# Message stage: VectorE's dot and cross products ahead of its one-hot matrix and its addition of sums

### What does this kernel compute?

```python
sh1 = sqrt(3) * edge_vectors / (norm(edge_vectors) + 1e-09)
h = silu(edge_lengths_embedding @ fc_w1 / sqrt(NB))            # NB = 8, 64 hidden
w = (h @ fc_w2 / sqrt(NH)).reshape(-1, NPATH, MUL)             # 5 paths x 64
s = node_features[:, :MUL][sender]
v = node_features[:, MUL:].reshape(-1, MUL, 3)[sender]
dot = einsum('eui,ei->eu', v, sh1)
crs = cross(v, sh1[:, None, :])
m0 = (w[:, 0] * s + w[:, 3] * dot * inv_sqrt3) * inv_sqrt2
m1 = (w[:, 1, :, None] * s[:, :, None] * sh1[:, None, :] + w[:, 2, :, None] * v
      + w[:, 4, :, None] * crs * inv_sqrt2) * inv_sqrt3
agg0 = segment_sum(m0, receiver); agg1 = segment_sum(m1, receiver)   # per node, / 16
...
```

### What was edited?

In each step of VectorE's loop the four instructions that make the dot and cross products (out of `vsh` into the second half of `feat`) are issued first, with their wait for `vsh`; the wait for TensorE's sums of step i-2, the one-hot matrix and the addition to `sums` come after them. The products with the path weights follow as before.

```diff
-                    dve.wait_ge(m_used, i + 1)
-                    one_hots(dve, g, hot[:, u % 2], sc, w)
-                    add_sums(i, u, w_before)
                     dve.wait_ge(m_vsh, i + 1)
                     dve.tensor_tensor(dot, v[:, :, 0, 1, :], v[:, :, 1, 2, :], ALU.add).then_inc(m_dot, 1)
                     dve.tensor_tensor(f[:, :, 1, 1, :], v[:, :, 2, 2, :], v[:, :, 1, 3, :], ALU.subtract)
...
                                       ALU.subtract).then_inc(m_cross, 1)
                     dve.wait_ge(m_dot, i * 2 + 1)
                     dve.tensor_tensor(dot, dot, v[:, :, 2, 3, :], ALU.add).then_inc(m_dot, 1)
+
+                    dve.wait_ge(m_used, i + 1)
+                    one_hots(dve, g, hot[:, u % 2], sc, w)
+                    add_sums(i, u, w_before)
```

### What did one profiled run look like?

One profiled execution on the slowest core, in us unless ns is written; L12 is line 12 of the kernel. 1 busy time (PEld: TensorE's weight loads), 2 busy tenths in 40 slices (PEclk: granted clock), 3 DMA queues, 4 the chain that ended last, 5 costly groups with the idle time before them and its releaser, 6 DMA issues. The chain is left out here.

```text
span 2771.9 us, 41314 instructions
## 1 busy us (share of the span) xinstructions
PE 2059.7 (74%) x9319; PEld 1551.1 (56%) x9319; DVE 2222.8 (80%) x3579; ACT 1523.3 (55%) x4291; POOL 1649.4 (60%) x1808
## 2 busy tenths in 40 slices
PE   3989999999999999759915666666566666656666
PEld 2777777777777777623304555455455555544554
DVE  6989999999899888745536887888787888888793
ACT  5777777777787777523323344444344444434443
POOL 5666666666666666442236666666666666666642
PEclk8999999999999999879957788787778878877888
DMA  6222222222222222569955666666566565656641
GB/s 201 70 78 81 82 82 82 82 81 79 84 81 78 81 78 81 144 150 257 257 169 169 175 171 175 171 173 172 166 172 177 165 176 164 178 165 171 177 131 44
DMA packets 157414, 379.08 MB, mean 137 GB/s; under 512 B 47810, under 2 KB 63298, under 8 KB 157186
## 3 DMA queue, kind: packets, MB, share of 16 engines
q0 software_dynamic: 100544, 309.00, 39.3%
q1 hardware_dynamic: 44946, 68.53, 8.4%
q10 hardware_dynamic: 11904, 1.34, 0.4%
HBM read 353.36 MB, written 37.07 MB: 141 GB/s over the span
## 5 line engine op out<-in xcount | busy, mean ns | idle before, releaser
L1363 POOL DMA_INDIRECT kv_e<-kv_rows,edge x752 | 718.5, 955 | 409.8 <-issue 222.3
L525 ACT ACTIVATE vsh<-feat,rec_a 128x256 f32<-128x256 f32 x1980 | 807.1, 497 | 4.6 <-DMA feat<-in_x_rows,idx 3.2
L489 POOL DMA_INDIRECT feat<-in_x_rows,idx x664 | 676.5, 1019 | 210.7 <-issue 205.5
L1546 PE MATMUL ps_sum<-kv_e,ident 128*128 128x264 f32 x1504 | 471.3, 474 | 378.4 <-issue 252.8
L1546 PEld LDWEIGHTS ps_sum<-kv_e,ident 128*128 128x128 f32 x1504 | 350.9, 239 | 480.1 <-issue 269.7
L573 PE MATMUL ps_a<-msg,hot 128*128 128x257 f32 x1312 | 411.7, 395 | 0.0
L575 PE MATMUL ps_a<-msg,hot 128*128 128x256 f32 x1312 | 392.2, 381 | 0.0
L555 PE MATMUL ps_w<-w,hid 64*128 64x320 f32 x1320 | 226.6, 462 | 90.2 <-DVE msg L639 76.8
L575 PEld LDWEIGHTS ps_a<-msg,hot 128*128 128x128 f32 x1312 | 250.1, 191 | 37.0
L573 PEld LDWEIGHTS ps_a<-msg,hot 128*128 128x128 f32 x1312 | 223.4, 190 | 65.4 <-issue 65.4
L1421 ACT ACTIVATE acc<-ps_sum 128x264 f32 x95 | 37.2, 391 | 386.8 <-issue 205.2
(11 more groups left out here) (420 smaller groups left out, 3361.6 us busy)
## 6 DMA issues: line engine op xcount, KB each, us to landing
ef<-in_ef_t SPq DMA_DIRECT2D x84, 256.0 KB
kv_e<-kv_rows,edge POOLq DMA_INDIRECT x752
rows_e<-rows SPq DMA_DIRECT2D x41, 272.0 KB
feat<-in_x_rows,idx POOLq DMA_INDIRECT x664
rows_e<-in_ef_t SPq DMA_DIRECT2D x1, 7446.0 KB, 26.8
kv_rows<-kv SPq DMA_DIRECT2D x20, 260.0 KB, 2.5
rows_e<-in_ef_t SPq DMA_DIRECT2D x1, 3706.0 KB
x<-x_rows SPq DMA_DIRECT2D x23, 128.0 KB
```

What stands on the lines that cost most here:

```text
L489: pool.indirect_dma_start(out=feat[:, u, c, 0, :, :].rearrange("p a b -> p (a b)"), out_offset=None, in_=g.x_rows, in_offset=bass.Indirect ...
L525: ins = act.activation(vsh[:, u % TURN, c, j, :, :], feat[:, u % TURN, c, 0, :, :], ACT.Copy, scale=rec_a[:, u % 2, c, 1 + j:2 + j])
L1363: pool.indirect_dma_start(out=kv[:, u, s, :], out_offset=None, in_=g.kv_rows, in_offset=bass.IndirectOffsetOnAxis(ap=edge[:, u, s, DH + 1: ...
L1546: mm = pe.matmul(out, g.ident[:], kv[:, u, s, D:], start=(s == 0), stop=False, skip_group_check=True)
```

### How fast was the old version?

| | us |
|---|---|
| median of 3 runs | 2772.79 |
| the profiled execution's own time | 2773.57 |
| its span in the profile | 2771.9 |
| PE busy | 2059.7 (74%) |
| DVE busy | 2222.8 (80%) |
| ACT busy | 1523.3 (55%) |
| POOL busy | 1649.4 (60%) |

### What was predicted before the run?

VectorE is nearly full, but ScalarE's vsh bounds each pair of steps: 7.11 + about 0.05 + 6.16 = 13.32 us against 13.29, +2 us over 82 pairs, hence 2773 us, between 2761 and 2785.

### Faster or slower?

New time over old: 1.0583, so slower.

The new order takes 2944.61 us (median of 10 runs, 2909.76 to 2969.13) against 2771.41 us (median of 10) for the old one: a ratio of 1.0583, 95% interval 1.0542 to 1.0624. Some executions, of whatever kernel, fall in a slower state of the chip; every ratio here is of the others alone, so it differs a little from the quotient of the medians, which are of all runs. The profiled execution took 2930.25 us.

What follows compares the result with a forecast made beforehand.

Steps and rivals of the forecast that it cites:

- its sum: Message stage: a pair of steps costs 7.11 + about 0.05 + 6.16 = 13.32 us against 13.29; +2 us over 82 pairs.
- another wait takes the place of the removed one: VectorE's idle time ahead of the one-hot matrix becomes about 1 us ahead of every second step's first dot product, for ScalarE.
- the 110.4 us of idle time: VectorE's idling ahead of the one-hot matrix over 164 steps, mostly for TensorE's sums; up to 110 us gained if nothing else bound.
- in the odd steps the small waits go away: VectorE's small waits in odd steps vanish, but the even step's start does not follow from them, so nothing is gained.
- a step without a pause: VectorE's message-stage step, 603.72 to the last product's end at 609.88: 6.16 us, one term of the pair's 13.32 us.
- the strongest way to slower: vsh reaches VectorE after 0.3 us instead of 0.05, uncovered: 0.25 us more per pair, kernel 20 us longer, 2793 us.

### Why was the prediction wrong?

The prediction was 2773 us, between 2761 and 2785, no change. Measured were 2944.61 us, a ratio of 1.0583 (1.0542 to 1.0624). Ratios in brackets are to the kernel before on the same chip; the new order itself was run on one chip only.

**The main cause** is on GpSimd, which the prediction left out of its sum. Four dot and cross instructions and the one-hot matrix, all of which read two SBUF tiles, now follow each other without a break. GpSimd's copy of the next indices, which starts 0.3 us after the first of them, is in 36 steps held until the last of the five has ended and takes 2.04 us (in 45 others that start at the same place it takes 0.5 us or less). GpSimd then is behind, finds VectorE's step already ended, and issues eight gathers in a row without its usual wait: 35 such series, against 13 in the old order, where a run of four such instructions held 12 gathers for 2.49 us. During these, TensorE's semaphore updates reach VectorE late: in one case the weights were shown as done at 226.93 us and released at 233.02. VectorE stops, mostly for 2.6 to 4.1 us, in 36 steps (13 in the old order); in this case TensorE then gets no work for 5.2 us, is granted half the clock, and the pair of steps takes 19.08 us instead of 13.23. Three runs show it. With GpSimd's gathers cut from four to three per step, and VectorE's order and the held copies kept, the new order took 2762.96 us (ratio to the kernel before 0.9956) with one such stop left inside the stage. With 2 us of further copies on GpSimd in every second step, and VectorE's old order, the kernel took 3402.22 us (1.1974), with 82 such stops and 82 series of eight gathers. With the addition, which reads PSUM, put between the second and the third of the four dot and cross instructions, the new order took 2823.44 us (0.9926), with no copy over 0.5 us behind the first of them and two series of eight.

**The SBUF hold.** The Trainium skill, page "SBUF — State Buffer", section "Who interferes with whom", says that a two-input instruction of VectorE with both inputs in SBUF contends with GpSimd's reads, through a port pair that one of the two holds alone. The trace agrees: a copy that takes 0.18 us by itself took 2.04 us in 36 cases, and ended with the one-hot matrix. Whether GpSimd is held changes from case to case: 36 copies with the same start, 0.3 us behind the first dot product, took 0.18 to 0.19 us, and 9 took 0.5 us. With the copy removed, a gather that normally takes 0.95 us took 2.22 us in 33 cases.

**Right: another wait takes the place of the removed one.** The prediction said that the wait for the sums two steps back would turn into about 1 us of waiting for ScalarE's `vsh` in every second step, and that a pair of steps would cost 13.32 us against 13.29. In pairs without a stop the wait is 1.13 us and the pair takes 13.23 us (213.01 to 226.24). So the 110.4 us of idle time were not there to be won: 82 times 1.13 us, 93 us, stand ahead of the first dot product instead.

**Wrong: "in the odd steps the small waits go away" as if that cost nothing.** This is the step that failed: the sum had a step without a pause at 6.16 us and nothing for waits of VectorE ahead of the first product with path weights, and these came to 96.4 us (3.2 in the old order). In the old order VectorE begins the odd step with one instruction that reads two SBUF tiles (the one-hot matrix, 0.69 us) and then one that reads PSUM; the index copy mostly got through after 0.43 to 0.47 us. That GpSimd can be held was to be seen in the old order's trace, in its 12 gathers of 2.49 us instead of 0.96 behind the four dot and cross instructions. The prediction looked at what VectorE and TensorE wait for, and not at what GpSimd can do while VectorE runs. GpSimd's four gathers take about 5 us of a 6.6 us step, so it could not take 2 us more.

**Wrong: the strongest way to slower.** It was put at a semaphore delay of 0.3 us and 20 us in all. The delay is small (`vsh` ended at 226.20, VectorE started at 226.24), and the loss was more than eight times as large (2944.61 - 2771.41 = 173 us), from a release of another engine.

**The sum as measured.** VectorE's idle time in the stage went from 121.0 to 271.9 us: 93 us are the expected waits for `vsh`, 44 us are waits for `vsh` beyond 1.13 us, which follow the stops and the half clock (137.2 in all), and 135 us are waits for TensorE ahead of the one-hot matrix, the addition and the first path product (31.7 + 6.6 + 96.4). Of these 108 us are the idle times of over 1.2 us in the 36 stops, and 5.5 us the wait for the stage's last sums, which the old order has too.

**A first explanation that fell.** That the copy as such was to blame was wrong: with it removed, the new order still took 2964.82 us (1.0449), 5.7% more than the old order without it (2805.58 us), since the gather was held in its place. And with three gathers per step the new order stayed 0.65% behind the old one (2762.96 against 2745.25 us). That small loss does not come from series of gathers: VectorE's waits for `vsh` in the stage (96.2 us) are longer than the waits ahead of the one-hot matrix that they replace (76.3 us). What makes them longer the runs don't settle.

**What stays open** is why TensorE's updates are late while GpSimd issues gathers without a rest, and why not always: of the 12 series behind a held gather in the old order five cost no stop, and with the index copy removed the old order had 20 steps with a stop and no series of eight. The trace shows the update times and that VectorE waits for them; the ends of matmuls in it are modelled, so it can't be said whether the results or only their semaphore updates were held. A run in which GpSimd alone gets a forced pause, with four gathers, was not made. Nor do the runs show what decides whether GpSimd is held, since copies with the same start of 0.3 us behind the first dot product took 0.18 and 2.04 us.

### What carries over to other kernels?

When VectorE instructions are reordered, list for each which memories its inputs come from, and what GpSimd starts at that moment: here a run of instructions with two SBUF inputs could hold GpSimd up for as long as it lasted (2.04 us for a copy of 0.18), and an instruction that read PSUM in between let it through after 0.5 us. Look in the trace of the kernel before for instructions of GpSimd that are longer than their like: they show that the hold is already there. GpSimd, off the critical path but with little slack, turned a hold of 2 us into a changed rhythm, and a pair of steps took 5.85 us more. The idle share of such an engine per step (here about 1 us of 6.6) belongs in the sum beside the waits of the busiest one.

### What did the runs show of the hardware?

- VectorE's waits for TensorE mostly ended late when GpSimd issued eight gathers in a row: VectorE's idle time was mostly 2.6 to 4.1 us in the new order, and 8.6 to 9.0 us in the old order with GpSimd set back, where VectorE went on some 2 us after the last gather. Five such series in the old order cost no stop.
- A copy of GpSimd could be held over a whole run of VectorE's instructions and not only over one: from 0.3 us behind the start of the first dot product to the end of the one-hot matrix, 2.03 to 2.04 us in 36 of 81 cases. In 9 it was let in between two of them (0.49 to 0.50 us), in 36 it went at once (0.18 to 0.19 us).
- A gather of GpSimd was held by the same kind of run: 2.48 to 2.49 us instead of 0.96 in 12 cases of the old order, 2.22 us instead of 0.95 in 33 cases of the new one without the copy.
- Within a wait of 5.2 us TensorE was granted 1.2 instead of 2.4 GHz: the eight weight matmuls behind it took 2.50 us instead of 1.35. In the new order 33 stretches of half clock fall into the stage, in the old one 5.
